# Attention scores as three float32r products in two row halves, in place of six bfloat16 products

## The diff under test

The two stacks hold float32r instead of bfloat16. A block is cut into two parts instead of three, and three products of parts are stacked instead of six, so that a head has 48 rows, or 50 with the maximum rows. Even heads lie in partitions 0 to 49 and odd heads in 64 to 113. ScalarE writes the first part straight from PSUM and VectorE the second, also from PSUM; the scale is applied to the weights when they are cut. Rows of ones in `k_stack` are written by two DMAs from a small tile in place of a GpSimd memset. Epsilon is the bias of the square root in place of a VectorE addition. Maximum rows are float32r, and four DMAs a unit bring them in place of two. Each block's read from scratch is two DMAs, one per row half. Late blocks are cut as soon as their product is there. The static model counts `st` at 1.2 columns' time in place of 2, and 650 ns for each pass of a keys/queries block.

```diff
-    PARTS = 6
+    PARTS = 3
     KR = PARTS * DH
     MR = KR + 2
+    HALF_ROWS = 64
...
-        veps = sb("veps", [P, T])
+        eps = sb("eps", [P, 1])
+        ones_row = sb("ones_row", [MR - KR, S])
...
-        full = sb("full", [P, 2, HALF])
-        rest = sb("rest", [P, 2, HALF])
         NPT = 3
-        parts = sb("parts", [P, NPT, 3, HALF], BF16)
-        stack = {"k": sb("k_stack", [P, H, S], BF16), "q": sb("q_stack", [P, H, S], BF16)}
+        parts = sb("parts", [P, NPT, 2, HALF], F32R)
+        stack = {"k": sb("k_stack", [P, H // 2, S], F32R), "q": sb("q_stack", [P, H // 2, S], F32R)}
+
+        def rows_of(w, hh, n):
+
+            r0 = hh % 2 * HALF_ROWS
+            return stack[w][r0:r0 + n, hh // 2, :]
...
-        mpart = sb("mpart", [P, 2, HB, 2, G], BF16)
-        mrow = sb("mrow", [2 * G, 2, HALF], BF16)
+        mpart = sb("mpart", [P, 2, HB, 2, G], F32R)
+        mrow = sb("mrow", [2 * G, 2, HALF], F32R)
...
+            sp.wait_ge(s_ones, 1)
+            for r0 in (0, HALF_ROWS):
+                sp.dma_start(stack["k"][r0 + KR:r0 + MR, :, :].bitcast(F32),
+                             ones_row[:].unsqueeze(1).broadcast_to([MR - KR, H // 2, S])).then_inc(s_kone, 16)
...
-                    for s0, n in ((0, 3), (3, 2), (5, 1)):
-                        sp.dma_start(to[:, s0:s0 + n, :], src[:, 0:n, :]).then_inc(s_scr[i], 16)
+                    sp.dma_start(to[:, 0:2, :], src).then_inc(s_scr[i], 16)
+                    sp.dma_start(to[:, 2:3, :], src[:, 0:1, :]).then_inc(s_scr[i], 16)
                 else:
-                    for s0, p0, n in ((0, 0, 3), (3, 1, 2), (5, 2, 1)):
-                        sp.dma_start(to[:, s0:s0 + n, :], src[:, p0:p0 + 1, :].broadcast_to([P, n, HALF]))\
-                          .then_inc(s_scr[i], 16)
+                    sp.dma_start(to[:, 0:2, :], src[:, 0:1, :].broadcast_to([P, 2, HALF])).then_inc(s_scr[i], 16)
+                    sp.dma_start(to[:, 2:3, :], src[:, 1:2, :]).then_inc(s_scr[i], 16)
 
             def to_stack(i):
                 w, c, j = kq_items[i]
-                sp.wait_ge(s_scr[i], 48)
-                sp.dma_start(stack[w][0:KR, c * 8:c * 8 + 8, j * HALF:(j + 1) * HALF],
-                             scratch[i].rearrange("h d s n -> (d s) h n")).then_inc(s_stack[i], 16)
+                sp.wait_ge(s_scr[i], 32)
+                for half in range(2):
+                    r0 = half * HALF_ROWS
+                    sp.dma_start(stack[w][r0:r0 + KR, c * 4:c * 4 + 4, j * HALF:(j + 1) * HALF].bitcast(F32),
+                                 scratch[i][half::2].rearrange("h d s n -> (d s) h n")).then_inc(s_stack[i], 16)
...
-                for k in range(2):
-                    sp.dma_start(stack["q"][KR + k:KR + k + 1, g * G:g * G + G, j * HALF:(j + 1) * HALF],
-                                 mrow[k * G:(k + 1) * G, u % 2, :]).then_inc(m_there[u], 16)
+                for half in range(2):
+                    for k in range(2):
+                        r, n = half * HALF_ROWS + KR + k, k * G + half * (G // 2)
+                        sp.dma_start(stack["q"][r:r + 1, g * 2:g * 2 + 2, j * HALF:(j + 1) * HALF].bitcast(F32),
+                                     mrow[n:n + G // 2, u % 2, :].bitcast(F32)).then_inc(m_there[u], 16)
...
+            nc.gpsimd.memset(ones_row[:], 1.0).then_inc(s_ones, 1)
...
-            nc.gpsimd.memset(stack["k"][KR:MR, :, :], 1.0).then_inc(s_kone, 1)
...
-                act.wait_ge(s_veps, j + 1)
-                nc.scalar.activation(std[:, j * HB:(j + 1) * HB], veps[:, j * HB:(j + 1) * HB], ACT.Sqrt)\
-                  .then_inc(s_std, 1)
+                if j == 0:
+                    act.wait_ge(s_eps, 1)
+                act.wait_ge(s_mv, j + 1)
+                nc.scalar.activation(std[:, j * HB:(j + 1) * HB], mv[:, j * HB:(j + 1) * HB, 1], ACT.Sqrt,
+                                     bias=eps[:, 0:1]).then_inc(s_std, 1)
...
-                nc.scalar.activation(full[:, i % 2, :], src, ACT.Identity, bias=half_bias[w][:, c:c + 1],
-                                     scale=SCALE)
+                    act.wait_ge(s_scr[i - NPT], 32)
                 nc.scalar.activation(parts[:, i % NPT, 0, :], src, ACT.Identity,
-                                     bias=half_bias[w][:, c:c + 1], scale=SCALE).then_inc(read_act, 1)
+                                     bias=half_bias[w][:, c:c + 1]).then_inc(s_part1, 1)
...
-                nc.scalar.copy(mrow[:, u % 2, :], misc[0:2 * G, 0:HALF // 2].bitcast(BF16)).then_inc(m_row, 1)
+                    act.wait_ge(m_there[u - 2], 64)
+                nc.scalar.copy(mrow[:, u % 2, :], misc[0:2 * G, :]).then_inc(m_row, 1)
...
-                nc.scalar.copy(halves(f)[0], take(f)).then_inc(s_high, 1)
+                src = take(f)
+                if f[0] in ("wk", "wq"):
+                    nc.scalar.mul(halves(f)[0], src, SCALE).then_inc(s_high, 1)
+                else:
+                    nc.scalar.copy(halves(f)[0], src).then_inc(s_high, 1)
...
-                nc.vector.tensor_scalar_add(veps[:, r], mv[:, r, 1], EPS).then_inc(s_veps, 1)
...
-                dve.wait_ge(read_act, read_by(at_fill[("kq", i)])[1])
-                link(nc.vector.tensor_tensor(rest[:, i % 2, :], full[:, i % 2, :], slot[:, 0, :], ALU.subtract))
-                link(nc.vector.tensor_copy(slot[:, 1, :], rest[:, i % 2, :]))
-                nc.vector.tensor_tensor(slot[:, 2, :], rest[:, i % 2, :], slot[:, 1, :], ALU.subtract)\
-                  .then_inc(s_parts, 1)
+                dve.wait_ge(s_part1, i + 1)
+                nc.vector.scalar_tensor_tensor(slot[:, 1, :], bank_of(at_fill[("kq", i)]), half_bias[w][:, c:c + 1],
+                                               slot[:, 0, :].bitcast(F32), ALU.add, ALU.subtract)\
+                  .then_inc(read_dve, 1)
...
-                nc.tensor.matmul(mx_bank[i % 2][:, 0:w], stack["q"][0:KR, hh, qb * P:(qb + 1) * P],
-                                 stack["k"][0:KR, hh, k0:k0 + w], start=True, stop=True).then_inc(mx_ready, 1)
+                nc.tensor.matmul(mx_bank[i % 2][:, 0:w], rows_of("q", hh, KR)[:, qb * P:(qb + 1) * P],
+                                 rows_of("k", hh, KR)[:, k0:k0 + w], start=True, stop=True).then_inc(mx_ready, 1)
...
-                    last = nc.tensor.transpose(misc[0:2 * G, b * P // 2:(b + 1) * P // 2].bitcast(BF16),
-                                               mpart[:, u % 2, b].rearrange("p k h -> p (k h)"), ident_bf[:])
+                    last = nc.tensor.transpose(misc[0:2 * G, b * P:(b + 1) * P],
+                                               mpart[:, u % 2, b].rearrange("p k h -> p (k h)").bitcast(F32),
+                                               ident[:])
...
-                    last = nc.tensor.matmul(st[hp][:, h, 0:w], stack["k"][0:MR, hh, kb * P:(kb + 1) * P],
-                                            stack["q"][0:MR, hh, q0:q0 + w], start=True, stop=True)
+                    last = nc.tensor.matmul(st[hp][:, h, 0:w], rows_of("k", hh, MR)[:, kb * P:(kb + 1) * P],
+                                            rows_of("q", hh, MR)[:, q0:q0 + w], start=True, stop=True)
```

More of the change, by code:

```diff
@@ L91, in layer_kernel @@
     SPLIT = ("wk", "wq", "wv", "x", "at")
-    reader = {"wk": "dve", "wq": "dve", "x": "dve", "kq": "act", "wr": "act", "lt": "act", "lg": "dve", "wv": "dve",
+    reader = {"wk": "dve", "wq": "dve", "x": "dve", "kq": "dve", "wr": "act", "lt": "act", "lg": "dve", "wv": "dve",
               "at": "dve", "v": "dve", "bt": "act", "wo": "act", "h": "dve", "ht": "act", "y": "dve"}
@@ L159, in put @@
             w = HALF - P * max(0, steps[k[0]][1] - HB * units[steps[k[0]][0]][1])
-            exp_end[k] = engine("act", engine("pe", 0, 2 * w / 2.4) + 70, 120 + 2 * w / 1.2)
+            exp_end[k] = engine("act", engine("pe", 0, 1.2 * w / 2.4) + 70, 120 + 2 * w / 1.2)
         elif what == "pv":
@@ L185, in put @@
             if kind in SPLIT or kind == "kq":
-                end = engine("act", end, 1150 if kind == "kq" else 480)
-                end = engine("dve", 0 if kind == "kq" and i > 3 else end, 1800 if kind == "kq" else 600)
+                end = engine("act", end, 650 if kind == "kq" else 480)
+                end = engine("dve", end, 650 if kind == "kq" else 600)
                 if kind == "kq":
@@ L192, in put @@
             if at_fill[k[0]] >= N_PRE:
-                now["misc"] = end - (1800 if kind == "kq" else 0)
+                now["misc"] = end
     def between(start=None, by=0):
@@ L257, in layer_kernel @@
                  or (w == "fill" and at_fill[k[0]] >= N_PRE)]
-    cuts_due, gets_due = [], []
+    gets_due = []
     dve_jobs = [("stats", (0,)), ("norm_x", (0,)), ("stats", (1,))]
@@ L276, in layer_kernel @@
             what, i = k[0]
[L277 to L280, removed]
+            if at_fill[k[0]] >= N_PRE:
                 get_all_but(0)
-            if what == "kq" and at_fill[k[0]] < N_PRE:
+            if what == "kq":
                 cut_now(i)
```

(87 more changed lines are left out.)

3 lines of the change are left out of this document (removed).

## The program it belongs to

```python
xn = _layernorm(x)
# attention
Q = (xn @ Wq.T + bq).reshape(B, S, H, d_head) * scale     # scale = d_head ** -0.25
K = (xn @ Wk.T + bk).reshape(B, S, H, d_head) * scale
V = (xn @ Wv.T + bv).reshape(B, S, H, d_head)
scores = where(causal, einsum('bqhd,bkhd->bhqk', Q, K), -inf)
out = einsum('bhqk,bkhd->bqhd', softmax(scores), V).reshape(B, S, D) @ Wo.T + bo
# experts
probs = softmax(xn @ Wr.T + br)
e = argmax(probs)
ffn = ((xn @ A[e].T) @ B[e].T / 64) * max(probs)
return x + out + ffn
```

## The kernel as it stood

| | us |
|---|---|
| three runs, median (lowest to highest) | 235.66 (232.29 to 236.18) |
| span of the profiled execution | 233.1 |
| TensorE busy (matmul) | 193.1 |
| VectorE busy | 165.7 |
| ScalarE busy | 106.8 |
| GpSimd busy | 45.8 |

### Its profile

How to read it: one execution, slowest core, us unless ns; L and a number is a source line. 1 busy time by engine, 2 the same in 40 slices (tenths; PEclk the granted TensorE clock), 3 DMA queues, 4 the chain that set the end, 5 groups by cost and what they waited for, 6 DMA issues and landing times.

```text
span 233.1 us, 3484 instructions
## 1 busy us (share of the span) xinstructions
PE 193.1 (83%) x1204; PEld 99.7 (43%) x1204; DVE 165.7 (71%) x461; ACT 106.8 (46%) x159; POOL 45.8 (20%) x61
## 2 busy tenths in 40 slices
PE   1004869867699798888999999999999999999954
PEld 1004649743355353444434544244444332564432
DVE  2999897889678738988798788877888877001312
ACT  2003546221355354102963368637565687466620
POOL 8992660000002113000002200120011201322400
PEclk9999999999779979999999999999999999999975
DMA  5940059997837544000000000000000000000202
GB/s 181 300 107 0 0 183 266 319 213 237 230 104 212 135 153 122 0 0 1 3 0 0 4 1 0 1 4 0 0 3 3 0 6 0 1 3 0 90 3 90
DMA packets 18241, 17.34 MB, mean 74 GB/s; under 512 B 3560, under 2 KB 17200, under 8 KB 18224
## 3 DMA queue, kind: packets, MB, share of 16 engines
q1 hardware_dynamic: 18224, 17.12, 26.1%
HBM read 9.71 MB, written 7.34 MB: 73 GB/s over the span
## 4 chain that ended last, share of the span: by engine, by line
PE 62%; DVE 21%; DMA 8%; issue 4%; ACT 3%; SPq 1%; POOLq 0%; POOL 0%; DVEq 0%
PE bank L1046 15%; PE bank L962 14%; PE st L1032 12%; PE bank L851 6%; PE bank L946 5%; DVE masked L789 5%; DVE veps L694 5%; PE bank L1017 3%; DMA q_stack<-stack_scratch 3%; DVE pm L787 2%; DMA q_stack<-mrow 2%; DMA x_sb<-in_L_attn_X 1%; PE bank L995 1%; DMA stack_scratch<-parts 1%; DVE rest L718 1%
## 5 line engine op out<-in xcount | busy, mean ns | idle before, releaser
L662 ACT ACTIVATE prob<-st 128x1024 f32<-128x1024 f32 (+3 forms) x96 | 73.6, 812 | 47.6 <-PE st L1032 47.5
L789 DVE CUSTOM_DVE_ANT_0 masked<-bank,causal 128x128 bf16<-128x128 f32 (+3 forms) x128 | 60.0, 484 | 9.9 <-PE bank L962 9.4
L962 PE MATMUL bank<-k_stack,q_stack 96*128 96x512 bf16 (+3 forms) x192 | 56.0, 338 | 8.1 <-DVE pm L789 4.3
L787 DVE TENSOR_REDUCE pm<-bank 128x1 f32<-128x512 f32 x64 | 44.0, 688 | 14.4 <-PE bank L962 13.7
L576 POOL TENSOR_SCALAR_AFFINE_SELECT prob<-prob 128x512 f32<-128x512 f32 x32 | 20.3, 635 | 168.3 <-ACT prob L662 168.3
L1032 PE MATMUL st<-q_stack,k_stack 98*128 98x512 bf16 (+3 forms) x192 | 43.3, 331 | 1.4 <-DMA q_stack<-mrow 1.4
L1046 PE MATMUL bank<-prob,v_aug 128*32 128x512 f32 (+3 forms) x384 | 41.1, 503 | 0.2 <-POOL prob L576 0.2
L962 PEld LDWEIGHTS bank<-k_stack,q_stack 96*128 96x128 bf16 x192 | 16.3, 98 | 54.3 <-DVE pm L789 33.0
L1032 PEld LDWEIGHTS st<-q_stack,k_stack 98*128 98x128 bf16 x192 | 17.3, 98 | 11.5 <-DMA q_stack<-mrow 1.6
L946 PE MATMUL bank<-b_T,hmT 128*128 128x256 f32 x64 | 17.0, 387 | 0.0
L851 PE MATMUL bank<-a_T,xnT 128*128 128x512 f32 x48 | 16.0, 454 | 0.6 <-ACT parts L605 0.6
(11 more groups left out here) (98 smaller groups left out, 201.0 us busy)
## 6 DMA issues: line engine op xcount, KB each, us to landing
stack_scratch<-parts SPq DMA_DIRECT2D x8, 384.0 KB, 3.5
k_stack<-stack_scratch SPq DMA_DIRECT2D x4, 768.0 KB, 5.7
q_stack<-stack_scratch SPq DMA_DIRECT2D x4, 768.0 KB, 6.4
stack_scratch<-parts SPq DMA_DIRECT2D x8, 256.0 KB, 3.6
x_sb<-in_L_attn_X SPq DMA_DIRECT2D x2, 512.0 KB, 4.9
stack_scratch<-parts SPq DMA_DIRECT2D x8, 128.0 KB, 4.3
out_dram<-x_sb SPq DMA_DIRECT2D x4, 256.0 KB, 2.1
prob<-in_L_ffn_A SPq DMA_DIRECT2D x1, 512.0 KB, 6.7
```

What stands on the lines that cost most here:

```text
L662: nc.scalar.activation(prob[:, s % NP, 2 * hp:2 * hp + 2, 0:w], st[hp][:, :, 0:w], ACT.Exp)\
L787: nc.vector.reduce_max(pm[:, u % 2, 0, h, b:b + 1], src[:, 0:w], AX.X).then_inc(mx_taken, 1)
L789: nc.vector.tensor_tensor_reduce(out=masked[:, i % 2, 0:w], in0=src[:, 0:w], in1=causal[:, HALF - w:HALF], scale=1.0, scalar=LOW, op0=ALU. ...
L962: nc.tensor.matmul(mx_bank[i % 2][:, 0:w], stack["q"][0:KR, hh, qb * P:(qb + 1) * P], stack["k"][0:KR, hh, k0:k0 + w], start=True, stop=Tr ...
```

## Timing with the edit

Slower: a run takes 15.6% more time than it did.

The changed kernel takes 274.7 us (median of four runs, 269.04 to 286.63) against 235.7 us before: slower, by a ratio of 1.166. Over the runs at the higher clocks alone, on both sides, the ratio is 1.156 (95% interval 1.134 to 1.177). The granted TensorE clock is given as a share of full speed, averaged over the span. The runs of the changed kernel differ from each other by their granted TensorE clock: 269.04 us at a mean clock of 0.836, 272.43 at 0.829, 276.98 at 0.813 (the profiled one), 286.63 at 0.777. Before, the profiled execution had 0.960.

A forecast was written before the change was run, and what follows sets the result against it. The prediction had the start waiting on a slow VectorE addition and TensorE busy 98% of the time from 129 to 210 us. 235.7 - 9 - 2 - 9 + 1 = 216.7, so 217 us, 207 to 228 in 8 of 10 cases.

The forecast's parts named there:

- early start: Before normalisation: ones by DMA and epsilon as bias let it start at about 7 us instead of 17.7; counted as 9 us.
- shorter cut: Keys/queries blocks: each loses a full-size ScalarE pass and two VectorE passes; 2 us gained ahead of the first scores.
- overlapping heads: Score products: a pair's heads in separate row halves run together, so 28 us under L1032 could halve; counted as 9 us.
- longer maximum rows: Maximum rows: being longer, with twice as many DMAs for them, they cost 1 us.
- slow case: Halves don't overlap, narrow float32r tiles add some 12 us on TensorE, late weights cancel the start's gain: 238 us; slower 0.02.
- The type costs little: Score matmuls: four 512-wide ones take 0.92 us in float32r against 0.86, so float32r was taken to cost little.

## Looking back

### Why the prediction was wrong

The forecast was 217 us: 9 us gained by the early start, 2 us by the shorter cut of the keys/queries blocks and 9 us by overlapping heads, and 1 us lost with the longer maximum rows. Measured were 274.7 us, 39 us more than before.

**The main cause is TensorE's clock, and the clock went because a score product feeds 48 or 50 rows of the array instead of 96 or 98.** The changed kernel's mean granted clock was 0.777 to 0.836 against 0.960 before. With 96 and 98 rows put back and all else kept, float32r, order and start, the kernel took 237.3 us at 0.950 to 0.977. With the rows halved in the bfloat16 kernel of before it went from 235.6 to 261.6 us at 0.874 to 0.919. The products for the maxima on 48 rows can be enough: with them alone narrowed, three of four runs took 263.3 to 263.5 us at 0.893 or 0.894, and the fourth 250.0 us at 0.965. The prediction took the clock as given; it named no case in which it falls, and this is the step that failed. Its slow case (halves that don't overlap, slow narrow tiles, 238 us) had the dear narrow tiles right and the halves wrong, and did not have the clock.

The rows show most in how long the clock stays down. The trace of every kernel here has a drop to half speed that begins between 45 and 61 us, not long after the first score products, with TensorE not full before it (9.21 of 13.00 us from 47 to 60 us in the kernel before). In the four kernels with 96 and 98 rows the clock stays down for 3 to 10 us. With the maxima's products on 48 rows it stays down for 17 us, with all score products on 48 and 50 for 20 us in bfloat16 and for 55 us, and 38 more after a short return, in the changed kernel, and for 143 us with both heads in one half. Why fewer rows do this is not shown.

The Trainium skill (TensorE: Matmul & The Clock Gate, Part 1) has the clock at 1.2 GHz when TensorE has been idle and at 2.4 GHz when it is kept busy. By that rule the clock would have come back here. The trace disagrees: from 76 to 106 us the changed kernel's TensorE was busy for 30.00 of 30.00 us at a granted clock of 0.53, and with more rows fed it was busy for 27.64 us at 1.00. The measurement decides.

**The early start: right.** Forecast 9 us; alone it brings 12.3 us in the medians (235.6 to 223.3), but at equal clocks 8.5 us (230.7 to 222.2), and in the traces TensorE is 8.8 us ahead at its 51st product and 10.6 at its 501st. The rest came with a higher clock. Normalisation starts at 8.4 instead of 17.7 us, and the weights and the second half of x, which the prediction feared, did not take it back.

**"The type costs little": wrong.** This was read from four float32r products of 512 columns in 0.92 us against four bfloat16 ones in 0.86. But those are wide products of one kind in a row, at 230 ns each. The score products are mixed with others and half of them have fewer than 512 columns, and their weight loads take 193 ns instead of 97: with 98 rows and 128 columns a product takes 275 ns in float32r and 219 in bfloat16. With 96 and 98 rows in both, the float32r kernel takes 237.3 us and the bfloat16 one 220.8, and at nearly equal clocks 235.9 and 221.3. So the type costs some 15 us, the doubled scratch bytes included, more than the early start brings. This is the second step that failed, and it alone would have spoilt the forecast: by span times mean clock, an estimate, the changed kernel would take about 233 us at the clock of the kernel before, 0.960, and so gain nothing.

**Overlap: right for the products by themselves, and worth nothing in the stream.** The forecast was that 0.86 us for four products could halve. Two row halves do work at the same time: four float32r products of 512 columns take 1.07 us in one half and 0.73 in two, 1.47 times faster. Four bfloat16 products of 98 rows take 1.03 us counted in the same way, from the first start to the last end (the 0.86 us leaves out what overlaps the product before), so the gain is 0.30 of 1.03 us and not a half. In the whole kernel the overlap is worth 52.6 us (327.3 us with both heads in one half, 274.7 in two), but all but some 9 us of that are clock, by span times mean clock. And at the full clock the overlap is paid for elsewhere. Set beside the float32r kernel with 96 and 98 rows, over the 687 steps from one product to the next, from the 251st on, that both made in the same place at the full clock, the changed kernel wins 14.6 us between score products and loses 13.5 us at steps to, from and between products of 128 rows with 128 weight columns (0.17 us later, in the median, from such a product to a score product). With all else the net is 0.2 us, where the forecast had 9.

The Trainium skill (TensorE: Matmul & The Clock Gate, Part 3) gives four products of 32 rows in four row tiles a measured speedup of 3.07. This case, with products of 50 rows in two row halves, shows 1.47, and no run here has four.

**The shorter cut: not shown.** With bfloat16 and full rows the new order, the shorter cut and halved scratch bytes together take 220.8 us against 223.3 with the early start alone. That is near the 2 us forecast, but the kernel before moved as much, from 235.6 to 233.1 us, between the two occasions. That the longer maximum rows cost 1 us was not separated either.

From run to run the medians go, with the shifts of clock in them: 235.6 us before; 223.3 with the early start; 220.8 with the new order, the shorter cut and half the scratch bytes; 237.3 with float32r; 327.3 with rows halved and both heads in one half; 274.7 with the heads in two halves. The last two together are the 37.4 us that fewer rows cost net.

A part of the rows' cost is not clock. In its profiled run the kernel with only the maxima on 48 rows lost 15.1 us of span at a mean clock of 0.965. Of these, 8.6 us go at the full clock, nearly all at changes between products of 48 rows and products of 98 or 128, where the next start comes 0.09 to 0.10 us later. With 48 and 50 rows the changes between those two cost nothing. What the engine does at such a change stays open, and so does whether padding the 48 rows inside the new layout would save the clock and the changes, which was not tried.

### What to carry to other kernels

A product that contracts over fewer rows takes as long at the same clock (385 ns for 48 rows and 512 bfloat16 columns, 386 for 96), but the chip may not grant it the same clock, and the products around it can start later: before giving rows up for a layout or for fewer products, look at the granted clock of the stretch afterwards, and compare the time of products that the change did not touch (here four of them took 1.12 us at the full clock and 2.00 us at the lower one). Read what a gain is worth from the whole stream: here the steps between score products won 14.6 us and the steps beside them lost 13.5. Try the independent parts of a bundle alone: here the early start with bfloat16 at full rows takes 223.3 us, 51 less than the bundle. Compare runs at equal clocks where the clock varies: 12.3 us between medians were 8.5 us at one clock. A type's price is read where its weight loads are exposed, between other work and on narrow tiles, not from a run of wide products.

### What the runs showed of the hardware

- A busy TensorE at its lower clock level: in the changed kernel the granted clock was 0.50 from 50 to 104 us and from 111 to 149 us with TensorE busy for 96% of the time or more, and with 96 and 98 rows instead of 48 and 50 it was 1.00 from 60 to 210 us.
- The lower level is not taken the same way in each run: four runs of the changed kernel lie at 0.777, 0.813, 0.829 and 0.836, 286.63 to 269.04 us.
- A change of row count delays the next product: 0.09 to 0.10 us between 48 and 98 or 128 rows with bfloat16 score products, nothing between 48 and 50; with float32r score products 0.17 us from 128 to 48 or 50 rows, against the same steps with 96 and 98.
- float32r weight loads of 128 columns take 193 ns where bfloat16 ones take 97, with 96 rows in both.
- Two float32r products in two row halves overlap, but don't halve the time: 1.07 to 0.73 us for four of 512 columns.
- Beside a GpSimd memset of 13.75 us a VectorE addition over 128 x 4 numbers took 10.82 us and ended within 0.03 us of the memset; the same addition for the second half of x, after the memset, took 0.17 us in the timeline of the kernel before.
